# Deeper store rings, last stores inside the attentions and two preloaded heads in a language-model tower

**Profiler page.** The page is one execution under the profiler, slowest core; times in us unless marked ns, Lnnn a source line. Parts: engine busy times, 40 slices in busy tenths (PEclk is TensorE's granted clock), DMA queues, the critical chain, the costliest instruction groups (busy, mean ns, idle before and its releaser), DMA issues.

```text
span 4109.4 us, 96067 instructions
## 1 busy us (share of the span) xinstructions
PE 3941.2 (96%) x32473; PEld 2833.9 (69%) x32476; DVE 3012.6 (73%) x5352; ACT 2676.3 (65%) x7120; POOL 2173.5 (53%) x1373
## 2 busy tenths in 40 slices
PE   6999998999677999999999999999999999999998
PEld 3666554666344777777777777777777777777777
DVE  3888547887786777777777777777777777777775
ACT  3677634777544766666667666766666666767675
POOL 1000001000046767676767777777777777776764
PEclk8999998999878999999999999999999999999999
DMA  6111132221103000110011100120011100111110
GB/s 163 37 42 46 25 102 76 59 51 39 62 1 130 21 19 22 51 53 22 19 43 42 42 19 22 51 54 22 19 33 51 43 19 22 54 51 24 24 26 23
DMA packets 103523, 177.37 MB, mean 43 GB/s; under 512 B 27540, under 2 KB 62128, under 8 KB 102960
## 3 DMA queue, kind: packets, MB, share of 16 engines
q1 hardware_dynamic: 102320, 169.70, 15.5%
q0 software_dynamic: 768, 2.10, 0.4%
HBM read 94.93 MB, written 23.07 MB: 29 GB/s over the span
## 4 chain that ended last, share of the span: by engine, by line
PE 68%; issue 1%; POOL 1%; DVE 0%; ACT 0%; DMA 0%; POOLq 0%; ACTq 0%; DVEq 0%; SPq 0%
PE PS L2282 23%; PE PS L2386 10%; PE PS L2362 8%; PE PS L2401 7%; PE PS L2351 5%; PE PS L2323 4%; PE PS L2332 4%; PE PS L2302 2%; PE PS L2292 2%; PE PS L2390 1%; PE PS L2371 0%; PE PS L2268 0%; POOL rinv L2201 0%; POOL swp L2191 0%; DVE rot L2637 0%
## 5 line engine op out<-in xcount | busy, mean ns | idle before, releaser
L2227 POOL TENSOR_TENSOR probs<-probs,prob_recip 128x512 f32<-128x512 f32 x384 | 568.6, 1483 | 394.7 <-DVE prob_recip L2666 394.7
L2282 PE MATMUL PS<-wqk,xT 128*128 128x512 f32 x1536 | 728.6, 597 | 7.9 <-DMA wqk<-in_L_ffn_Wqkv 7.9
L938 DVE TENSOR_REDUCE maxima<-PS 128x1 f32<-128x512 f32 x1024 | 631.6, 679 | 123.3 <-PE PS L772 122.7
L902 ACT ACTIVATE probs<-PS 128x512 f32<-128x512 f32 x1024 | 519.7, 603 | 154.2 <-PE PS L786 153.6
L2191 POOL TENSOR_TENSOR swp<-raw,table 128x512 f32<-128x512 f32 x384 | 611.0, 1601 | 1.1 <-DVE ss L2608 1.0
L2537 ACT ACTIVATE probs<-probs,neg 128x128 f32<-128x128 f32 x1536 | 596.7, 400 | 7.1 <-DVE neg L2660 6.0
L2201 POOL TENSOR_TENSOR rinv<-ssm,power 128x32 f32<-128x32 f32 x96 | 524.5, 5463 | 9.9 <-DVE ssm L2615 9.0
L2282 PEld LDWEIGHTS PS<-wqk,xT 128*128 128x128 f32 x1536 | 279.2, 192 | 288.7 <-issue 278.9
L2386 PE MATMUL PS<-xnT,w 128*128 128x128 f32 x3840 | 476.5, 275 | 0.9 <-issue 0.9
L772 PE MATMUL PS<-k_stack,q_stack 112*128 112x512 f32 (+1 forms) x1024 | 430.3, 442 | 35.2 <-PEq L640 18.4
L2386 PEld LDWEIGHTS PS<-xnT,w 128*128 128x128 f32 x3840 | 452.7, 192 | 2.2 <-issue 2.1
(11 more groups left out here) (281 smaller groups left out, 7710.7 us busy)
## 6 DMA issues: line engine op xcount, KB each, us to landing
V_window<-V SPq DMA_DIRECT2D x180, 256.0 KB, 2.9
wqk<-in_L_ffn_Wqkv SPq DMA_DIRECT2D x12, 1024.0 KB, 5.9
w<-in_L_ffn_W SPq DMA_DIRECT2D x18, 640.0 KB
q_stack<-spin_qk SPq DMA_DIRECT2D x128, 80.0 KB
k_stack<-spin_qk SPq DMA_DIRECT2D x128, 80.0 KB
q_stack<-tok_qk SPq DMA_DIRECT2D x128, 64.0 KB, 2.7
k_stack<-tok_qk SPq DMA_DIRECT2D x128, 64.0 KB, 2.8
spin_qk<-shared SPq DMA_DIRECT2D x32, 256.0 KB
```

The source lines that it names most:

```text
L902: act.activation(probs[:, k // 2, (k % 2) * CH:(k % 2 + 1) * CH], ST(r, k), ACT.Exp).then_inc(exp_done, 1)
L938: dve.tensor_reduce(maxima[:, k // 2, k % 2:k % 2 + 1], SM(r, k), AX.X, ALU.max).then_inc(sm_maxed, 1)
L2227: pool.tensor_tensor(view, view, psr[:, 4 * q:4 * q + 4].rearrange("p (h o) -> p h o", o=1) .to_broadcast([P, 4, P]), ALU.mult).then_inc(p ...
L2282: mm = pe.matmul(wide(kind, half, j), xT[:, k, at:at + P], rhs, start=(k == 0), stop=(k == DC - 1))
```

**Starting point.**

| what | value |
|---|---|
| median of 3 timed runs | 4120.03 us (4109.42 to 4121.28) |
| profiled execution, its own time | 4111.19 us |
| profiled execution, span | 4109.4 us |
| granted TensorE clock, mean | 0.976 of full speed |
| TensorE matmul busy | 3941.2 us, 96% of the span |
| VectorE / ScalarE / GpSimd busy | 3012.6 / 2676.3 / 2173.5 us |
| first attention's scores begin | 91.95 us |
| second attention's scores begin | 634.89 us |

**Computes.**

```python
# 2048 tokens (2 x 1024), EMBED 256, 16 heads of 16
x = emb[inp]
q, k, v = split(x @ Wq.T + bq), split(x @ Wk.T + bk), split(x @ Wv.T + bv)
scores = jnp.einsum('bhqd,bhkd->bhqk', q, k) * scale
ctx = jnp.einsum('bhqk,bhkd->bhqd', jax.nn.softmax(scores, axis=-1), v)
h = merge(ctx) @ Wo.T + bo
...
x = _layernorm(h)
q, k, v = split(x @ Wq.T + bq), split(x @ Wk.T + bk), split(x @ Wv.T + bv)
q_stp = q @ Wqs.T + bqs                       # three components per head
cross_kv = jnp.cross(k @ Wks.T + bks, v @ Wvs.T + bvs, axis=-1)
scores = (jnp.einsum('bhqd,bhkd->bhqk', q, k) + jnp.einsum('bhqc,bhkc->bhqk', q_stp, cross_kv)) * temp
h = h + merge(softmax(scores) @ v) @ Wo.T + bo
```

**Patch.** The first stage's `high` and `low` get four slots (in a buffer that is unused then) and the second's three. Two heads instead of five are loaded inside each projection stage. The store of the last unit, and in the second stage of the last spin half, is issued by SyncE at the start of the attention, and so is the wait for all stores. In the second stage the spin tiles move ahead of the units on all engines, so that four of the five, and then the fifth, come before the third and the fourth unit, and the cross product is done in place.

```diff
-EARLY = 5
+OUT_RING = 4
+EARLY = 2
...
 def token_projections(...)
-        high = c.sb(ctx, "high", [P, 2, CH], F32R)
-        low = c.sb(ctx, "low", [P, 2, CH], F32R)
+        high, low = (c.H[:, 8 * i:8 * i + 8, :]....rearrange("p (n t) -> p n t", n=OUT_RING).bitcast(F32R) for i in range(2))
...
-                    r = n - (len(units) - 1 - EARLY)
-                    if 0 <= r < EARLY:
+                for n in range(len(units) - 1):
+                    store(sp, n)
+                    r = {9: 0, 11: 1}.get(n)
+                    if r is not None:
                         if r == 0:
                             sp.wait_ge(cleared, 3)
...
                         stack_loads(c, sp, (qs, ks), scratch, r, r, HD, loaded)
-                for u in range(2):
-                    sp.wait_ge(stored[u], 32 * len(units) // 2)
                 sp.wait_ge(wo_loaded, 32)
+                late.append(lambda sp: store(sp, len(units) - 1))
...
-                    wait(act, stored[n % 2], 32 * (n // 2))
+                    wait(act, stored[n % OUT_RING], 32 * (n // OUT_RING))
...
+        def last_store(sp):
+            for store in late:
+                store(sp)
+            for u in range(OUT_RING):
+                sp.wait_ge(stored[u], 32 * len(units) // OUT_RING)
+        return last_store
...
+SPIN_RING = 3
 def spin_projections(...)
...
+                for ch in range(CHUNKS):
+                    store(sp, 4 * ch)
+                    store_spins(sp, ch, 0)
+                    store(sp, 4 * ch + 1)
+                    store(sp, 4 * ch + 2)
...
+                    if ch >= 2:
+                        stack_loads(c, sp, (qs, ks), scratch, ch - 2, ch - 2, HD + 4, loaded)
+                    if ch + 1 < CHUNKS:
+                        store_spins(sp, ch, 1)
+                        store(sp, 4 * ch + 3)
                 sp.wait_ge(wo_loaded, 32)
+                late.append(lambda sp: store_spins(sp, CHUNKS - 1, 1))
+                late.append(lambda sp: store(sp, len(units) - 1))
...
                 def project_chunk(ch):          # TensorE
+                    spin(ch, 0)
                     query_key(4 * ch)
-                    spin(ch, 0)
+                    spin(ch, 1)
                     query_key(4 * ch + 1)
-                    spin(ch, 1)
+                    spin(ch, 2)
                     values(2 * ch)
+                    spin(ch, 3)
                     query_key(4 * ch + 2)
-                    spin(ch, 2)
+                    spin(ch, 4)
                     query_key(4 * ch + 3)
-                    spin(ch, 3)
                     values(2 * ch + 1)
-                    spin(ch, 4)
...
-            attend(c, V, qs, ks, first, loaded, context, HD, {})
+            attend(c, V, qs, ks, first, loaded, context, HD, {"sp": {0: last_store}})
...
-                    "sp": {RING - 1: lambda sp: m.load(c, sp)},
+                    "sp": {0: last_stores, RING - 1: lambda sp: m.load(c, sp)},
```

More of the change, by code:

```diff
@@ L74, in stack_loads, with token_projections @@
                           scratch[part, bass.ds(it, 1), 0:rows, :].rearrange("o r s -> (o r) s")).then_inc(loaded[r], 16)
-def token_projections(c, V, qs, ks, scratch, loaded, w, spin_w):
+def token_projections(c, V, qs, ks, scratch, loaded, w, spin_w, stored):
     nc, ins = c.nc, c.ins
@@ L90, in token_projections @@
         whole = c.sb(ctx, "whole", [P, 2, CH])
-        high = c.sb(ctx, "high", [P, 2, CH], F32R)
-        low = c.sb(ctx, "low", [P, 2, CH], F32R)
+        high, low = (c.H[:, 8 * i:8 * i + 8, :].rearrange("p t d -> p (t d)").rearrange("p (n t) -> p n t", n=OUT_RING).bitcast(F32R) for i in range(2))
         ids_loaded, ident_loaded, id_step = c.sem("ids_loaded"), c.sem("ident_loaded"), c.sem("id_step")
@@ L98, in token_projections @@
         qk_done, qk_whole, qk_high, qk_low = c.sem("qk_done"), c.sem("qk_whole"), c.sem("qk_high"), c.sem("qk_low")
-        stored = [c.sem("stored0"), c.sem("stored1")]
         v_done, v_out = c.sem("v_done"), c.sem("v_out")
         units = [(ch, which, m) for ch in range(CHUNKS) for which in range(2) for m in range(DC)]
+        late = []
         with nc.Block() as block:
@@ L115, in _, with store @@
                     load_spin_weights(c, sp, spin_w)
-                for n, (ch, which, m) in enumerate(units):
+                def store(sp, n):
+                    ch, which, m = units[n]
                     b, off = ch // 2, (ch % 2) * CH
@@ L121, in _ @@
                         sp.dma_start(scratch[2 * which + half, it0:it0 + HPC, 0:HD, off:off + CH],
-                                     src[:, n % 2, :].bitcast(F32)).then_inc(stored[n % 2], 16)
-                    r = n - (len(units) - 1 - EARLY)
-                    if 0 <= r < EARLY:
+                                     src[:, n % OUT_RING, :].bitcast(F32)).then_inc(stored[n % OUT_RING], 16)
+                for n in range(len(units) - 1):
+                    store(sp, n)
+                    r = {9: 0, 11: 1}.get(n)
+                    if r is not None:
                         if r == 0:
                             sp.wait_ge(cleared, 3)
-                            for u in range(2):
-                                sp.wait_ge(stored[u], 32 * len(units) // 4)
+                            for u in range(OUT_RING):
+                                sp.wait_ge(stored[u], 16 * len(units) // OUT_RING)
                         stack_loads(c, sp, (qs, ks), scratch, r, r, HD, loaded)
-                for u in range(2):
-                    sp.wait_ge(stored[u], 32 * len(units) // 2)
                 sp.wait_ge(wo_loaded, 32)
+                late.append(lambda sp: store(sp, len(units) - 1))
             @block.gpsimd
@@ L199, in _ @@
                     wait(act, qk_low, n - 1)
-                    wait(act, stored[n % 2], 32 * (n // 2))
+                    wait(act, stored[n % OUT_RING], 32 * (n // OUT_RING))
                     act.activation(whole[:, n % 2, :], c.PS[:, 4 + n % 2, :], ACT.Identity, bias=bias, scale=by).then_inc(qk_whole, 1)
-                    act.activation(high[:, n % 2, :], c.PS[:, 4 + n % 2, :], ACT.Identity, bias=bias, scale=by).then_inc(qk_high, 1)
+                    act.activation(high[:, n % OUT_RING, :], c.PS[:, 4 + n % 2, :], ACT.Identity, bias=bias, scale=by).then_inc(qk_high, 1)
             @block.vector
@@ L226, in split @@
                     dve.wait_ge(qk_high, n + 1)
-                    dve.tensor_tensor(low[:, n % 2, :], whole[:, n % 2, :], high[:, n % 2, :].bitcast(F32), ALU.subtract).then_inc(qk_low, 1)
+                    dve.tensor_tensor(low[:, n % OUT_RING, :], whole[:, n % 2, :], high[:, n % OUT_RING, :].bitcast(F32), ALU.subtract).then_inc(qk_low, 1)
                 def add_bias(g):
@@ L279, with spin_projections @@
 SPIN_LOADS = 13
-def spin_projections(c, V, qs, ks, scratch, loaded, context, w, s, shared):
+SPIN_RING = 3
+def spin_projections(c, V, qs, ks, scratch, loaded, context, w, s, shared, after):
     nc, ins = c.nc, c.ins
@@ L294, in spin_projections @@
         bqs = c.sb(ctx, "bqs", [P, DC])
-        whole, high, low = (shared[:, 2 * CH * i:2 * CH * (i + 1)].rearrange("p (n t) -> p n t", n=2) for i in range(3))
-        high, low = high.bitcast(F32R), low.bitcast(F32R)
+        whole = c.sb(ctx, "whole", [P, 2, CH])
+        high, low = (shared[:, SPIN_RING * CH * i:SPIN_RING * CH * (i + 1)].rearrange("p (n t) -> p n t", n=SPIN_RING).bitcast(F32R) for i in range(2))
         folded = c.sb(ctx, "folded", [P, spins, DC, 96])
@@ L299, in spin_projections @@
         five = c.sb(ctx, "five", [96, spins, CH])
-        products = c.sb(ctx, "products", [96, 2, CH])
-        cross = c.sb(ctx, "cross", [96, CH])
         s_high = c.sb(ctx, "s_high", [96, 2, CH], F32R)
         s_low = c.sb(ctx, "s_low", [96, 2, CH], F32R)
+        last_high, last_low = (c.X[0:96, 4 * i:4 * i + 4, :].rearrange("p t d -> p (t d)").rearrange("p (n t) -> p n t", n=2).bitcast(F32R) for i in range(2))
         power_set, scaled, wo_loaded, empty_stored = c.sem("power_set"), c.sem("scaled"), c.sem("wo_loaded"), c.sem("empty_stored")
@@ L307, in spin_projections @@
         x_turned, x_taken = c.sem("x_turned"), c.sem("x_taken")
-        qk_done, qk_whole, qk_high, qk_low = c.sem("qk_done"), c.sem("qk_whole"), c.sem("qk_high"), c.sem("qk_low")
-        stored = [c.sem("stored0"), c.sem("stored1")]
+        qk_done, qk_whole = c.sem("qk_done"), c.sem("qk_whole")
+        qk_high, qk_low, spin_split, spin_stored, stored = (after[n] for n in ("qk_high", "qk_low", "spin_split", "spin_stored", "stored"))
+        late = []
         v_done, v_out, fold_done, fold_out = c.sem("v_done"), c.sem("v_out"), c.sem("fold_done"), c.sem("fold_out")
         spin_done, spin_out, multiplied, crossed = c.sem("spin_done"), c.sem("spin_out"), c.sem("multiplied"), c.sem("crossed")
-        spin_high, spin_split, spin_stored = c.sem("spin_high"), c.sem("spin_split"), c.sem("spin_stored")
+        spin_high = c.sem("spin_high")
```

(79 more changed lines are left out.)

**Forecast.** TensorE is busy almost throughout, so only how much earlier each attention starts was taken to count: 18 us at the first seam plus 14 at the second, 32 from 4120, 4088; stated 4087 us, range 4073 to 4100.

**Outcome.** Faster: a run takes 1.1% less time than it did.

The changed kernel takes 4071.25 us (median of 4 runs, 4070.84 to 4071.53); the kernel before took 4114.73 us in the same comparison (4 runs, 4109.2 to 4121.28). The ratio is 0.9894, 95% interval 0.9874 to 0.9913: 43.5 us less by the medians. The two profiled executions differ by 40.2 us in their spans (4109.4 and 4069.2 us). So 3.3 us of the 43.5 are only the place of the two profiled executions among their runs.

The account below looks back on a forecast made before the run.

Parts of the forecast that it names:

- The direction and the mechanism at the seams: Where each projection stage hands over to an attention: only the earlier attention starts count, 32 us; the rest stays the same.
- The gap at the first seam: TensorE's 16.0 us standstill before the first attention's scores: 2 us stay; 24 fewer loads save 10 us of issue.
- The projections that finish earlier: Token stage: with four slots ScalarE passes most of its 29.9 us of store waits, so projections end 4 us earlier.
- The second seam: Spin stage to second attention: of the 18.4 us gap about 4 us stay, so 14 us are saved.
- The fear that the third to fifth head come late: Both attentions: TensorE waits about 6 us for each head behind the last stores, 36 us, giving 4124 us.

**Why the prediction was right about the two seams and wrong about the projections.**

The change acts at two seams, where a projection stage hands over to an attention. The prediction took 18 us off at the first and 14 us at the second and came to 4087 us, with a range of 4073 to 4100 us. Measured are 4071.25 us, 1.75 us below that range.

**Main cause.** Before the change both attentions had to start behind SyncE's queue of stores and head loads; the change shortens what stands in that queue and lets the projections run ahead of it. TensorE's first scores start 24.0 us earlier (91.95 to 67.97 us), and the spin stage up to the second scores is 14.3 us shorter (133.75 to 119.49 us). At the first seam 9.2 us are projections that end earlier (75.92 to 66.68 us, by TensorE's last projection) and 14.75 us are a smaller gap behind them (16.04 to 1.29 us); at the second seam all of it is the gap (18.39 to 3.19 us), of which 0.9 us went back to slower projections in between. There the first spin projection began 1.6 us later in its stage, at a granted clock of 0.88 and 0.91 from 6 to 22 us into it, where the kernel before had 1.00.

**The direction and the mechanism at the seams: right.** The prediction said that only the starts of the two attentions count, and that the rest keeps its time. The first attention took 409.19 us before and 409.21 us after, up to the next stage.

**The gap at the first seam: right.** The prediction kept 2 us of the 16.0 and so took 14 us, and it counted 10 us of queue time for the loads of three heads; 14.75 us came. Putting five heads back in front alone made this gap 12.3 us, putting the last stores and their waits back inside alone made it 5.2 us: the loads are the larger part, 11.0 us to 3.9.

**The projections that finish earlier: too small, and for the wrong reason. This is the step that failed.** The prediction saw ScalarE wait 29.9 us for stores to leave the ring of two, put this down to stores that share SyncE's queue with the loads of five heads, and gave 4 us for it. Measured are 9.2 us, and the head loads have next to nothing to do with them: with four slots and five heads back in front the projections ended at 67.91 us (66.68 after the change), while with rings of two and only two heads they ended at 76.45 us, as before (75.92). With the heads and the last stores both as before, and only the deeper rings, they ended at 65.48 us. What the ring bridges are waits that fall before any head is loaded. The kernel before shows them in its timeline:

```profile
25.15 0.35 SPq L121 DMA_DIRECT2D tok_qk<-low  x1
...
34.13 0.69 ACT L201 ACTIVATE whole<-PS,bqk 128x512 f32<-128x512 f32 x1 [7.04 <-DMA tok_qk<-low]
...
36.85 2.78 PE L162 MATMUL PS<-XT,wq 128*128 128x512 f32 x4 [3.73 <-DVE XT L221]
...
41.69 5.18 DVE L254 MEMSET k_stack<- 32x6144 f32 x1 [1.34 <-ACT high L202]
...
47.62 0.33 SPq L121 DMA_DIRECT2D tok_qk<-low  x1
...
49.82 0.69 ACT L201 ACTIVATE whole<-PS,bqk 128x512 f32<-128x512 f32 x1 [5.84 <-DMA tok_qk<-low]
...
60.54 0.69 ACT L201 ACTIVATE whole<-PS,bqk 128x512 f32<-128x512 f32 x1 [2.57 <-DMA tok_qk<-low]
...
63.08 0.37 SPq L73 DMA_DIRECT2D q_stack<-tok_qk  x1
```

Up to the copy at 60.54 us four of the seven waits had passed, 7.04 + 2.29 + 5.84 + 2.57 = 17.7 of the 29.9 us, and the first head load is issued only at 63.08 us. After the change the same copy, that of the eleventh of the sixteen units (half the heads' queries or keys of 512 tokens), starts at 52.51 us, 8.0 us earlier.

These early waits do not all have one source. The first two end with stores that were issued by 25.50 and 28.25 us and landed 8.6 and 9.4 us later; the DMA engines were busy throughout then (share 1.00 from 25 to 30 us, 0.96 from 30 to 35 us), but no run tests whether that is why. The third, 5.84 us, is put down to a store as well, yet that store was issued only at 47.62 us and landed 1.9 us after its issue. What held it was VectorE: it cleared `k_stack` for 5.18 us, from 41.69 us on, before it made the data of the store. TensorE stood still for 3.73 us before 36.85 us and for 2.53 us before 52.53 us; after the change it has neither stop. A sum of waits over a stage was read as one thing; their places in time would have told the size and the cause.

**The second seam: right.** 14 us were forecast, 14.3 came. The parts are not those at the first seam: with the last stores back inside, the second gap was 11.5 us, with five heads 8.8 us, with the old order of spins 4.6 us, with rings of two 3.0 us, against 3.2 us after the change. So the late stores are worth most here (8.3 us), then the loads (5.6 us), the order 1.4 us, and the third slot nothing.

**The fear that the third to fifth head come late: did not happen.** After the change the loads of the third head are issued from 71.38 us, those of the fourth from 81.40 us, and the longest single wait of VectorE's maxima for score matmuls is 2.5 us in the first 1250 us.

**What the sum leaves.** 18 us were forecast for the first seam and 24.0 came, 5.2 us of the difference in the step that failed; 14 us were forecast for the second and 14.3 came. A further 2.0 us fell behind the second start, where nothing was changed (3474.5 and 3472.5 us; in the six kernels with parts undone it took 3470.4 to 3476.1 us, so this is the spread of that part), and 3.3 us are the place of the profiled executions among their runs. So 43.5 us came where 32 were forecast. The prediction also started from 4120 us, and the kernel before took 4114.73 us in the comparison, another 5.3 us. That the time fell 1.75 us outside the range is therefore partly chance: these last three amounts have nothing to do with the change.

**The parts do not replace each other.** With only the rings left (and the order of spins) the kernel took 4103.8 us, with only the two heads 4096.09 us, with rings and two heads but the last stores inside 4087.7 us, with two heads and late stores but rings of two 4081.36 us, with all of it 4071.25 us. At the first seam the rings alone brought 10.2 us (first scores at 81.76 us), two heads and late stores without the rings 11.8 us (80.18 us), and both together 24.0 us: earlier projections and a shorter queue behind them add up there. At the second seam the rings alone brought nothing (a gap of 20.8 us for 18.4). Each of these places is from one execution; two kernels with rings of two ended their projections 2.6 us apart (73.82 and 76.45 us).

**What to carry to other kernels.**

Where a stage ends for all engines together, its end is the later of the computation and of the queue that issues its transfers; list both ends separately before you size a change, and move out of the stage whatever the next one does not need at once: loads for later, and waits for stores that nobody reads yet. When a ring's wait is long in sum, look at when each wait falls, at what was in the queue then, and at what held up the store that it is put down to. Here four slots ended the late waits as well as the early ones, even with five heads in the queue, while two slots with only two heads left 9.2 us of late waits (12.2 us before the change). What the shorter queue bought was the end of the stage (a gap of 1.3 us in place of 12.3).

**What the runs showed of the hardware.**

The landing of a store took several times as long as its issue. In the changed kernel SyncE issued the last two token stores in 1.10 us, by 69.03 us, and went on at 71.38 us, 2.35 us later; behind the last eight stores of the spin stage, issued by 600.58 us, it took until 604.82 us, 4.2 us. The Trainium skill, page "DMA: Bandwidth & Descriptors", section "Anatomy of one DMA — SWDGE (gpsimd) path", puts a fixed cost of about 2.0 us on a DMA and says that it is "dominated by completion latency, not setup latency". The first of the two numbers lies near it, though these stores are issued by SyncE and not by GpSimd; the second is more.

The granted clock in the first 28 us of the spin stage was not the same in kernels with the same work there. From 14 to 28 us into the stage the kernel before had 1.00, the changed one 0.91 and then 1.00, the one with five heads in front 0.50 throughout, the lower of the two levels (1.2 and 2.4 GHz), after the same 4.82 us of TensorE work in the 8 us before. The first spin projection began 27.9 us into the stage before the change, 29.5 us after it and 36.1 us with five heads in front, a difference as large as some of the parts that were tested here, which is why the gaps and ends above are read from the traces and not from the medians alone.
